# Feed-forward tiles four slots earlier in each step of a fused attention and FFN kernel, with v made in the spare score banks

**Profile.** The page is one execution under the profiler, slowest core; times in us unless marked ns, Lnnn a source line. Parts: engine busy times, 40 slices in busy tenths (PEclk is TensorE's granted clock), DMA queues, the critical chain, the costliest instruction groups (busy, mean ns, idle before and its releaser), DMA issues.

```text
span 3840.4 us, 76848 instructions
## 1 busy us (share of the span) xinstructions
PE 3188.9 (83%) x21879; PEld 2597.5 (68%) x21879; DVE 2560.6 (67%) x5119; ACT 1934.1 (50%) x4782; POOL 1765.6 (46%) x1960
## 2 busy tenths in 40 slices
PE   1588888888889888888888888988888888988865
PEld 1466667776777667777677676777667777767654
DVE  6344556767666777677676676667767667676767
ACT  1355555555555445555555555555555554555431
POOL 3344544445444544544444454444444454445431
PEclk8799999999999999999999989999999999999987
DMA  5333442223333333223322333323332333332320
GB/s 202 80 96 87 110 113 78 73 78 104 96 83 93 82 94 96 80 74 107 101 75 77 91 89 102 93 78 84 97 96 75 82 101 98 83 85 80 89 73 17
DMA packets 226593, 345.15 MB, mean 90 GB/s; under 512 B 56656, under 2 KB 101712, under 8 KB 226384
## 3 DMA queue, kind: packets, MB, share of 16 engines
q1 hardware_dynamic: 226384, 342.60, 32.5%
HBM read 112.73 MB, written 25.17 MB: 36 GB/s over the span
## 4 chain that ended last, share of the span: by engine, by line
PE 47%; DVE 26%; issue 12%; POOL 5%; ACT 4%; SPq 3%; DMA 1%; DVEq 1%; ACTq 1%; POOLq 0%
PE ps L719 9%; PE ps L736 8%; PE ps L616 8%; PE ps L618 7%; PE ps L617 7%; DVE nmax L1018 7%; DVE rot L984 4%; PE ps L703 4%; PE ps L704 4%; POOL arena L1177 2%; DVE fstats L939 2%; ACT arena L877 2%; DVE h L949 2%; DVE qtmp L1055 1%; DVE qtmp L947 1%
## 5 line engine op out<-in xcount | busy, mean ns | idle before, releaser
L1177 POOL TENSOR_SCALAR arena<-arena,rinv 128x128 f32<-128x128 f32 (+7 forms) x1029 | 775.7, 754 | 1764.5 <-DVE rinv L1026 1763.1
L854 ACT ACTIVATE arena<-ps,nmax 128x128 f32<-128x128 f32 (+7 forms) x1029 | 765.7, 744 | 1400.0 <-DVE nmax L1018 1394.8
L1018 DVE TENSOR_REDUCE nmax<-ps 128x1 f32<-128x128 f32 (+7 forms) x1029 | 770.5, 749 | 549.7 <-PE ps L706 542.2
L719 PE MATMUL ps<-identf,arena 128*128 128x128 f32 x4612 | 744.4, 287 | 233.3 <-POOL arena L1177 125.7
L877 ACT COPY arena<-ps 128x512 f32<-128x512 f32 (+3 forms) x1539 | 693.4, 485 | 122.4 <-PE ps L736 91.4
L719 PEld LDWEIGHTS ps<-identf,arena 128*128 128x128 f32 x4612 | 506.7, 144 | 334.9 <-issue 162.5
L703 PE MATMUL ps<-kh,qs 128*128 128x384 f32 (+5 forms) x1541 | 567.9, 370 | 105.5 <-ACT v L830 70.6
L736 PE MATMUL ps<-arena,v 128*64 128x256 f32 (+1 forms) x5120 | 555.6, 363 | 0.0
L704 PE MATMUL ps<-kl,qs 128*128 128x384 f32 (+5 forms) x1541 | 538.6, 351 | 0.0
L736 PEld LDWEIGHTS ps<-arena,v 128*64 128x64 f32 x5120 | 345.2, 137 | 165.6 <-issue 0.5
L1163 POOL TENSOR_TENSOR rot<-rot 128x512 f32<-128x512 f32 x263 | 358.1, 1362 | 111.4 <-DVE rot L984 111.4
(11 more groups left out here) (210 smaller groups left out, 6230.5 us busy)
## 6 DMA issues: line engine op xcount, KB each, us to landing
qs<-rot SPq DMA_DIRECT2D x1040, 64.0 KB, 2.0
kh<-rot SPq DMA_DIRECT2D x1040, 64.0 KB, 2.0
kl<-rot SPq DMA_DIRECT2D x1040, 64.0 KB, 2.0
w_in<-win_split SPq DMA_DIRECT2D x66, 512.0 KB, 3.7
w_v<-wv_split SPq DMA_DIRECT2D x33, 512.0 KB, 3.2
w_out<-wout_split SPq DMA_DIRECT2D x33, 512.0 KB, 3.9
resid<-in_x SPq DMA_DIRECT2D x9, 1024.0 KB, 5.6
mid<-resid SPq DMA_DIRECT2D x32, 256.0 KB, 2.3
```

What stands on the lines that cost most here:

```text
L719: mm = pe.transpose(ps[:, 4 + tg % 2, j * P:(j + 1) * P], prob(u, (j0 + j) * P, P), identf[:, :])
L854: act.activation(prob(u, 0, w).rearrange("p (c k) -> p c k", k=chunk), src, ACT.Exp, bias=nmax[:, u % STATS:u % STATS + 1], scale=1.0, acc ...
L1018: dve.tensor_reduce(nmax[:, u % STATS:u % STATS + 1], ps[:, b0:b0 + w // chunk, 0:chunk], axis=AX.XY, op=ALU.max, negate=True).then_inc(ma ...
L1177: pool.tensor_scalar(pr, pr, rinv[:, u % STATS:u % STATS + 1], 1.0, ALU.mult, ALU.mult).then_inc(prob_ok, 1)
```

**Timings so far.**

| | before |
|---|---|
| time, median of 3 runs | 3840.79 us (3839.21 to 3840.81) |
| profiled execution, its own time | 3842.21 us |
| span of the profile | 3840.4 us |
| mean granted TensorE clock | 0.936 of full speed |
| TensorE busy | 3188.9 us (83%) |
| VectorE busy | 2560.6 us (67%) |
| ScalarE busy | 1934.1 us (50%) |
| GpSimd busy | 1765.6 us (46%) |
| chain of waits that ended last | TensorE 47%, VectorE 26%, issue 12% |

**Computes.**

```python
def layernorm(x): return (x - mean(x)) / sqrt(var(x) + 1e-5)

def attn(x):                                  # T = 1024, D = 256
    q, k, v = split_heads(x @ W_in.T + b_in)  # 16 heads of 64
    q, k = rope(q, sin, cos), rope(k, sin, cos)
    att = softmax(where(tril, q @ k.T / 8, -inf))
    return merge_heads(att @ v) @ W_out.T + b_out

def ffn(x):                                   # inner width 704
    gate, y = fp4_linear(x, w_gate), fp4_linear(x, w_up)
    return fp4_linear(silu(gate) * y, w_down)

def fp4_linear(x, w):                         # both operands are rounded to FP4
    return quant_dequant(x) @ quant_dequant(w).T   # a scale for each block of 16

x = x + attn(layernorm(x))
x = x + ffn(layernorm(x))
```

**Patch.** FFN tiles begin in slots 2 and 16 of a step instead of 6 and 20, so each of their parts runs four slots earlier. The first tile's layer norm and short quantisation now lie in slots 1 to 4, which run together with the end of the step before; the last step therefore begins them for the first tile of the tail, and the tail leaves them out there (`begun`). The pieces of v are made in slots 4 to 7 instead of 5 to 8, alternating between banks 1 and 3; none uses bank 7 any more. Scores of units 8 and 9 wait for the copies out of these banks. In the last step of a batch row the first FFN tile is loaded after the first store of `mid` instead of after three. The tail's loops are unrolled.

```diff
--- before.py
+++ after.py
@@ -100,7 +100,7 @@
 
 
 XT_SLOT, GU_SLOT, HT_SLOT, DN_SLOT = 3, (4, 6, 7, 9), (14, 15), 16
-FFN0 = (6, 20)
+FFN0 = (2, 16)
 FFN0_TAIL = (0, 1, 2, 3)
 TAIL_SLOTS = DN_SLOT + 4
 Q_OPS = 9
@@ -118,7 +118,7 @@
 
 
 QKV0 = {1: 0, 0: UNITS // 2}
-V_SLOT = (5, 6, 7, 8)
+V_SLOT = (4, 5, 6, 7)
 
 
 ROPE_ADD, ROPE_LO = ((2, 3), (4, 5)), ((5, 6), (7, 8))
@@ -132,7 +132,7 @@
 
 def v_bank(k):
 
-    return (1, 3, 1, 7)[k]
+    return (1, 3)[k % 2]
 
 
 LN_CHUNKS = NT // 2
@@ -364,6 +364,10 @@
                                spare(k, D + FFP, FF), operand[:, 2:4, 0:FFP].rearrange("p a (k t) -> p a k t", t=P),
                                spare(k, D + FFP + FF, STAT_W), 6 - k))
 
+        def begun(k, j, at):
+
+            return (k, j) == (0, 0) and at + FFN0[0] <= SLOTS - UNITS
+
         def tail_count(k, j):
 
             return (B - 1) * G + j if k < 2 else j
@@ -568,12 +572,12 @@
                         ffn_load(s.b - 1, 2 * s.g + 2, 0)
                 place(s.qkv(0), 0, 1)
                 if s.last:
-                    for c in range(3):
-                        mid_store(s, c)
-                if s.last:
+                    mid_store(s, 0)
                     sp.wait_ge(mid_out[0], 16 * (s.b + 1))
                     settle(sp)
                     ffn_load(s.b, 0, 0)
+                    for c in (1, 2):
+                        mid_store(s, c)
                 if s.ffn:
                     ffn_store(s.b - 1, 2 * s.g + 1, 1, s.nf)
                     if not s.last:
@@ -646,8 +650,8 @@
                     pe.wait_ge(w_v_ok, 16 * (s.n + 1))
                 if k < 2:
                     pe.wait_ge(rope_mul, 4 * s.qkv(1) + k + 3)
-                elif k == 2:
-                    pe.wait_ge(v_ok, 4 * s.n + 1)
+                else:
+                    pe.wait_ge(v_ok, 4 * s.n + k - 1)
                 for t in range(2):
                     tok = slice((2 * k + t) * P, (2 * k + t + 1) * P)
                     for kt in range(KD):
@@ -690,8 +694,8 @@
                     pe.wait_ge(placed[p][u % 16 // 8], PLACED * (s.n + 1))
                 if u >= 2 or not s.first:
                     pe.wait_ge(exp_ok, UNITS * s.n + u - 1)
-                if u == 8:
-                    pe.wait_ge(v_ok, 4 * s.n + 3)
+                if u in (8, 9):
+                    pe.wait_ge(v_ok, 4 * s.n + u - 5)
                 if u in (24, 25):
                     pe.wait_ge(rope_mul, 4 * s.qkv(0) + u - 21)
                 chunk = w if w <= TH else w // 2
@@ -798,13 +802,11 @@
 
             def ffn(s, slot):
                 if s.ffn:
-                    if slot == FFN0[0] + XT_SLOT:
-                        pe.wait_ge(v_ok, 4 * s.n + 4)
                     for m in range(2):
                         ffn_piece(streams[m], s.nf, slot - FFN0[m])
 
             steps(pe, (scores, pv, transposes, ffn, fill, proj))
-            with pe.Fori(0, 2) as j:
+            for j in range(2):
                 for slot in range(-1, TAIL_SLOTS):
                     for k, stream in enumerate(tail):
                         ffn_piece(stream, tail_count(k, j), slot - FFN0_TAIL[k])
@@ -923,7 +925,7 @@
                         ffn_piece(streams[m], s.nf, slot - FFN0[m])
 
             steps(act, (y_part, exp, ffn, pt_copies, fill))
-            with act.Fori(0, 2) as j:
+            for j in range(2):
                 for slot in range(-1, TAIL_SLOTS):
                     for k, stream in enumerate(tail):
                         ffn_piece(stream, tail_count(k, j), slot - FFN0_TAIL[k])
@@ -1141,9 +1143,11 @@
             dve.wait_ge(t_mm, NGRP * B * G + GROUP0[HEAD - LAG])
             for stream in tail[1:]:
                 dve.memset(stream.h[:, FF:FFP], 0.0)
-            with dve.Fori(0, 2) as j:
+            for j in range(2):
                 for slot in range(-1, TAIL_SLOTS):
                     for k, stream in enumerate(tail):
+                        if begun(k, j, slot - FFN0_TAIL[k]):
+                            continue
                         ffn_chain(stream, tail_count(k, j), slot - FFN0_TAIL[k])
                         ffn_piece(stream, tail_count(k, j), slot - FFN0_TAIL[k])
 
@@ -1233,10 +1237,11 @@
                     pool.tensor_tensor(r4, r4, bout_t.unsqueeze(1).broadcast_to([P, 2, 2, P]), ALU.add).then_inc(bias_add, 1)
 
             steps(pool, (bias, ln, rope, normalise, ffn))
-            with pool.Fori(0, 2) as j:
+            for j in range(2):
                 for slot in range(-1, TAIL_SLOTS):
                     for k, stream in enumerate(tail):
-                        ffn_piece(stream, tail_count(k, j), slot - FFN0_TAIL[k])
+                        if not begun(k, j, slot - FFN0_TAIL[k]):
+                            ffn_piece(stream, tail_count(k, j), slot - FFN0_TAIL[k])
 
 # ---- launch: one core; kernel() lays the arrays out ----
 def kernel(L0_attn_x, L0_attn_W_in, L0_attn_b_in, L0_attn_W_out, L0_attn_b_out, L0_ffn_w_gate, L0_ffn_w_up, L0_ffn_w_down):
```

**Effect.** The edit cost 0.96% of the run time.

| | before | after |
|---|---|---|
| time, median of 4 runs | 3840.0 us | 3875.95 us (3873.34 to 3885.96) |
| ratio, 95% interval | | 1.0096 (1.0083 to 1.0109) |
| span of the profile | 3840.4 us | 3876.3 us |
| mean granted TensorE clock | 0.936 | 0.958 |
| TensorE busy | 3188.9 us | 3120.1 us |

The account below looks back on a forecast made before the run. The prediction took no single engine as the bound, with TensorE and VectorE taking turns. It kept 3 of 5 us a step, 28 x 3 = 84 us, plus 2 us in the tail, giving 3755 us, between 3695 and 3825.

Parts of the forecast that it names:

- The saving of an ordinary step times 28 is the change: All 28 steps with FFN tiles: each was to save 3 us, 84 us together.
- VectorE's wide quantisation fits into slots 12 to 15, which stay at about 13 us: Slots 12 to 15: VectorE's load was to become about 6.3 + 7 = 13 us with the first tile's wide quantisation.
- Slots 16 to 23 fall from 28.8 us to TensorE's 24 or so: Slots 16 to 23: VectorE's load was to fall to about 19 us, TensorE's 23 to 24.5 to bound them, 4 us less.
- Slots 24 to 31 fall by 1.5 us, since gate and up products leave: Slots 24 to 31: they were to lose products too and become perhaps 1.5 us shorter.
- the way to a slower kernel: Slots 8 to 15 and 24 to 31: wide quantisation delays long score maxima, net loss 2 us a step, 3895 us; slower had chance 0.11.
- Slots 0 to 7 grow by 1 to 1.5 us, from a down product and the first gate products: Slots 0 to 7: taking a down product and the first gate products was to cost 1 to 1.5 us.
- Earlier pieces of v save 1 us a step: Scores waiting for ScalarE's copies of v: most of 10.6 us in 460 was to go, 1 us a step after overlap.
- The tail saves 2 us: Tail after the last step: unrolled and with its first tile begun, it was to save 2 us.
- 3 us forecast for every step with FFN tiles: Each of 28 steps with FFN tiles: 3 of 5 us saving kept, since the moved work meets new waits.

**Why the prediction was wrong.**

The prediction was 3755 us and faster; the kernel took 3876 us and was slower by 0.96%. **The main cause is a load that comes late at the boundaries between batch rows.** The first FFN tile of a batch row is now needed in slot 1 instead of slot 5, but SyncE issues its load only behind 24 placements (transfers that lay q and k out for the scores, 15.5 us of issuing) and behind the store of the attention's result, which it reads back. VectorE waited for it 46.5 us in eight places. With the store and the load put ahead of the placements and nothing else changed, the kernel took 3834.3 us, 41.6 us less than the changed kernel, and was faster than the kernel before by 0.15% (ratio 0.9985, 0.9976 to 0.9995). On the issue cost, the Trainium skill says on its page "DMA: Bandwidth & Descriptors", section "Issuing engines are not separate DMA queues", that the sequencer's time to start a DMA is usually small beside the DMA itself. Here an issue took 0.59 us and a placement landed 2.0 us after its issue, so one issue is smaller, but 24 in a row are 15.5 us of queue, and that decides.

Step by step:

- *The saving of an ordinary step times 28 is the change.* This step failed. It priced one ordinary step and never looked at the first and last steps of a batch row, which are half of the 28. The 7 first steps lost 36.0 us, the first slots after the last step 6.4, the 7 last steps 18.4; the 14 ordinary steps gained 16.1. The diff moved the load's place in SyncE's order, and the prediction didn't ask when the load is issued and when it is now needed.
- *VectorE's wide quantisation fits into slots 12 to 15, which stay at about 13 us.* It held in 3 of the 14 ordinary steps: 13.05 us, VectorE 12.73 busy. In the other 11 the same work took 14.1 us, with VectorE busy 12.80 us and a granted clock of 0.88, as against 1.00 in those three and in every ordinary step before. So these slots grew by 0.8 us in the mean, where nothing was forecast. In the last steps VectorE also has the next row's layer norm there: 15.06 us became 18.67, with VectorE busy 18.22. Cutting the norm's columns on VectorE to a sixteenth (an eighth in one of its operations) shortened a last step by 2.7 us in the new order (with the load early) and by 2.3 us in the old, but left VectorE busy for 16.35 of 16.80 us in slots 12 to 15 of the new one. So VectorE fills these slots, but a simple meeting of norm and quantisation isn't shown to be the cause; that split stays open.
- *Slots 16 to 23 fall from 28.8 us to TensorE's 24 or so.* They took 27.07 us, and 27.4 in the mean of the ordinary steps. TensorE's work was priced rightly (15.84 + 7.42 = 23.3 us), but it doesn't bound all eight slots: it fills slots 16 to 19 (15.84 of 16.45 us), while in slots 20 to 23 it is busy only 7.42 of 10.62 us, GpSimd 9.00. The gate work of the second tile now queues there between rope parts and normalisations, and TensorE waits 3.2 us for the latter. Cutting that work to one column, with the load early, took 1.0 us off slots 20 to 23 and, in one run, 34.5 us off the span; 2.2 us of TensorE's wait for GpSimd's normalisations stayed. The prediction counted two engines and not the third.
- *Slots 24 to 31 fall by 1.5 us, since gate and up products leave.* They grew by 0.2 us (25.2 to 25.4). TensorE's work fell, but the second tile's wide quantisation now stands in slots 26 to 29, among the long maxima. With the load early and this quantisation on a quarter of its columns the slots took 23.4 us and the kernel 3778.3 us, 56 us less than with the early load alone. This was the mechanism named as the way to a slower kernel; it took back the gain of these slots, and was not what made the kernel slower. That the 3895 us named for it lies near the measured time is chance.
- *Slots 0 to 7 grow by 1 to 1.5 us, from a down product and the first gate products.* In the mean 31.5 us became 32.2, so by 0.6 us. A down product was there already: it went from slot 4 to slot 0.
- *Earlier pieces of v save 1 us a step.* The wait named for it, of TensorE for ScalarE's copies, went: 70.6 us in the whole kernel before. As part of the whole change, slots 8 to 11 took 10.4 us instead of 11.8. But the v part alone made the kernel slower, 3872.8 us: with the second tile's down product still in slot 4, ordinary steps grew by 1.8 us, of which 1.4 us in slot 10, where TensorE ran at the lower of its two clock levels; steps without FFN tiles shrank by 3.2 us. So the saving depends on what stands beside it.
- *The tail saves 2 us.* It saved 2.2.

Of 3 us forecast for every step with FFN tiles the ordinary ones gave 1.15 us. Had the boundaries been free of the late load and the last steps like the ordinary ones, the kernel would have gained some 40 us (28 x 1.15, 6.6 in the first four steps, 2 in the tail), an estimate, and about half of the forecast. So two errors stand apart: an unseen wait that set the sign, and a step's saving that was 2.6 times too large.

**What to carry to other kernels.**

When work is moved earlier in a software pipeline, list for its inputs when they are issued and when they land, at the loop's boundaries too: a queue that issues in order puts its whole backlog in front of them. A sum made on one ordinary step is valid only for the ordinary steps; price the first and last of each group by their own rows. And count every in-order engine in the target slots, since an engine at half load overall (GpSimd 46% here) can fill the four slots into which work is moved (9.00 of 10.62 us); short of full, its long operations still delay the short ones that others wait for.

**What the runs showed of the hardware.**

- Some VectorE operations that overlap one of GpSimd take far longer. In the changed kernel a VectorE tensor_scalar on 44 columns took 1.16 us in a last step while GpSimd added a bias of 512 columns, and ended with it (2264.19 and 2264.23). So it was in all seven last steps (1.16 to 1.19 us); the other 57 of its kind took 0.19 us. A tensor_reduce over 704 columns just before took 0.88 us with GpSimd busy or idle. VectorE and GpSimd, changed kernel:

```profile
2263.07 1.16 DVE L942 TENSOR_SCALAR fstats<-fstats 128x44 f32<-128x44 f32 x1
```

```profile
2262.91 1.28 POOL L1237 TENSOR_TENSOR resid<-resid,arena 128x512 f32<-128x512 f32 x1
```

  The Trainium skill, page "SBUF — State Buffer", section "Who interferes with whom", says that a VectorE tensor_scalar in a two-port mode and GpSimd lock each other out for a whole instruction. The ends that coincide agree with that. It is part of why cutting the norm's columns took so little off VectorE: one pair of its narrow operations took 1.43 us instead of 0.49 beside GpSimd's bias addition.
- Moving work can free VectorE without taking any from it. VectorE ran its 5119 instructions in 2461.4 us instead of 2560.6. A third of this is one operation, the FFN's layer norm on 256 columns, 58 times: 0.96 us in the mean and up to 1.37 beside GpSimd's additions before, 0.40 us in its new slots.
- A lighter stretch for TensorE can cost clock. With v alone moved earlier, slots 8 to 11 had 58 recorded matmuls instead of 76, after slots 4 to 7 with TensorE busy 14.75 of 16.05 us, and the granted clock over them was 0.73, so part of the stretch at 1.2 and part at 2.4 GHz. In the changed kernel slots 12 to 15, with 68 recorded matmuls instead of 90, took 14.1 us at 0.88 in 11 ordinary steps and 13.05 us at 1.00 in three: about 1 us of time for the same work. The other way round, where a stretch became denser the clock was higher: slots 20 to 23 had 56 recorded matmuls in 14.8 us before, at 0.77, and 52 in 10.6 us after, at 1.00. This is the kernel before:

```profile
2050.00:2064.76 14.76, 10.22 (x56) 7.85 (x54) 11.30 (x26) 6.75 (x19) 8.56 (x10) 0.77 0.06 15
```

  Over the whole changed kernel TensorE's busy time fell by 69 us while the mean clock rose from 0.936 to 0.958.
